# A mixture of experts on one core: the second product in three products of 16 bit halves

## The edit

w2 is loaded where it can be split in place like w1 and w3, and split into halves scaled by a power of two. ScalarE takes the sum of squares of each expert's w2, and the scale is worked out together with that of w1 and w3. The low halves of all weights are made by VectorE, in one operation each (scale, then subtract the high half), in the loop that builds the one-hot rows; GpSimd makes none, and ScalarE no scaled copy. In the experts h is evicted as a 16 bit high half by ScalarE and a low half by VectorE, and the second product is the sum of three products of halves.

```diff
 # sync engine, gpsimd (route)
+                sp.wait_ge(padded, 1)
                 for e in range(E):
-                    sp.dma_start(W2[:, e, 0:HC - 1, :], ...).then_inc(w_in, 16)
-                    sp.dma_start(W2[0:HL, e, HC - 1, :], ...).then_inc(w_in, 16)
-                sp.wait_ge(w_in, 16 * 2 * E)
+                    sp.dma_start(W2X[:, 2 * e + 1:2 * e + 3]..., ...).then_inc(w2_in[e], 16)
+                    sp.dma_start(W2X[0:HL, 2 * e + 2, HK - 1, :], ...).then_inc(w2_in[e], 16)
+                g.memset(W2X[:, 2::2, HK - 1, :], 0.0).then_inc(padded, 1)
-                for m in range(2 * E):
-                    g.wait_ge(hi_r, 2 * (m + 1))
-                    g.tensor_tensor(WS[:, m, LO], WX[:, m + AHEAD], WS[:, m, HI], ALU.subtract).then_inc(lo_r, 1)
-                g.wait_ge(lo_r, 2 * E)
 # vector (route), ahead of the softmax
-                v.tensor_reduce(bound[:], big[:, :, 0], X, ALU.max).then_inc(bound_r, 1)
+                v.tensor_reduce(bound[:, 0:1], big[:, :, 0], X, ALU.max).then_inc(bound_r, 1)
+                v.wait_ge(squared2, E)
+                v.tensor_reduce(bound[:, 1:2], big2[:, :, 0], X, ALU.add).then_inc(bound_r, 1)
                 v.wait_ge(bound_ps, 1)
+                v.tensor_reduce(peak[:], ps[0:1, BND, 0:P], X, ALU.max).then_inc(bound_r, 1)
+                v.wait_ge(bound_ps, 2)
...
+                v.tensor_copy(hscale[:].bitcast(I32), bits[3][:, 1:2]).then_inc(aggr, 1)
...
+                v.tensor_copy(yscale[:].bitcast(I32), bits[2][:, 0:1]).then_inc(aggr, 1)
 # vector (route), the one-hot loop
+                def w_lo(m):
+                    v.wait_ge(hi_r, m + 1)
+                    v.scalar_tensor_tensor(WS[:, m, LO], WX[:, m + AHEAD], wscale[:, 0:1], WS[:, m, HI], ALU.mult, ALU.subtract).then_inc(lo_r, 1)
+                def w2_lo(m):
+                    v.wait_ge(hi2_r, m + 1)
+                    v.scalar_tensor_tensor(W2S[:, m, LO], W2X[:, m + 1], wscale[:, 1:2], W2S[:, m, HI], ALU.mult, ALU.subtract).then_inc(lo2_r, 1)
                 for t in range(NT):
+                    if t % 2 == 0:
+                        w_lo(t // 2)
+                    else:
+                        w2_lo(t // 2)
 # scalar (route)
+                for e in range(E):
+                    s.wait_ge(w2_in[e], 32)
...
+                    s.activation(squares, W2X[:, 2 * e + 1:2 * e + 3]..., ACT.Square, accum_out=big2[:, e]).then_inc(squared2, 1)
                 for m in range(2 * E):
                     if m >= AHEAD:
                         s.wait_ge(lo_r, m - AHEAD + 1)
-                    s.activation(WS[:, m, HI], WX[:, m + AHEAD], ACT.Copy, scale=wscale[:]).then_inc(hi_r, 1)
-                    s.activation(WX[:, m + AHEAD], WX[:, m + AHEAD], ACT.Copy, scale=wscale[:]).then_inc(hi_r, 1)
+                    s.activation(WS[:, m, HI], WX[:, m + AHEAD], ACT.Copy, scale=wscale[:, 0:1]).then_inc(hi_r, 1)
+                    w2_hi(m)     # W2S[:, m, HI] <- W2X[:, m + 1] * wscale[:, 1:2], after lo2_r >= m
 # tensor (experts)
                 def shrink(i, e):
-                    for k in range(HC):
-                        m = pe.matmul(ps[:, AY, 0:C], hT[0:rows[k], k], W2[0:rows[k], bass.ds(e, 1), k, :]...)
+                    terms = [(k, px, pw) for px, pw in ((HI, HI), (HI, LO), (LO, HI)) for k in range(HC)]
+                    pe.wait_ge(y_cp, i + 1)
+                    pe.wait_ge(ht_hi, 2 * (i + 1))
+                    for n, (k, px, pw) in enumerate(terms):
+                        if n == 2 * HC:
+                            pe.wait_ge(ht_lo, 2 * (i + 1))
+                        m = pe.matmul(ps[:, AY, 0:C], hT[:, px, k], W2S[:, bass.ds(2 * e + k // HK, 1), pw, k % HK, :]...)
 # scalar (experts)
                 def turned(i):
                     s.wait_ge(ht_ps, i + 1)
-                    s.activation(hT[:, 0:4], ps[:, AT]..., ACT.Copy).then_inc(ht_cs, 1)
+                    for n, (a, b) in enumerate(((0, 4), (4, HC))):
+                        s.activation(hT[:, HI, a:b], ps[:, AT + n, 0:(b - a) * P]..., ACT.Copy).then_inc(ht_hi, 1)
                 with s.Fori(1, NTS) as i:
+                    turned(i - 1)
                     s.wait_ge(h_r, 2 * i)
                     silu(i)
-                    turned(i - 1)
 # vector (experts)
                 def turned(i):
                     v.wait_ge(ht_ps, i + 1)
-                    v.tensor_copy(hT[:, 4], ps[:, AT + 1, 0:P]).then_inc(ht_cp, 1)
-                    v.tensor_copy(hT[0:HL, 5], ps[0:HL, AT + 1, P:2 * P]).then_inc(ht_cp, 1)
+                    for n, (a, b) in enumerate(((0, 4), (4, HC))):
+                        v.wait_ge(ht_hi, 2 * i + n + 1)
+                        v.tensor_tensor(hT[:, LO, a:b], ps[:, AT + n, 0:(b - a) * P]..., hT[:, HI, a:b], ALU.subtract).then_inc(ht_lo, 1)
```

More of the change, by code:

```diff
@@ L25 @@
 HL = H - (HC - 1) * P
+HK = HC // 2
 KR = 3 * D + 2
@@ L644, in phase_c, with route @@
         expert = sb("expert", [1, NTS], I32, c)
[L647 to L652, removed]
+        with ExitStack() as wts:
+            WX = sb("WX", [P, 2 * E + AHEAD, CK, H], F32, wts)
+            WS = WX[:].rearrange("p m k h -> p (m k h)").bitcast(F16).rearrange("p (m a k h) -> p m a k h", a=2, k=CK, h=H)
+            unscale = sb("unscale", [P, 1], F32, wts)
+            W2X = sb("W2X", [P, 2 * E + 1, HK, C], F32, wts)
+            W2S = W2X[:].rearrange("p m k c -> p (m k c)").bitcast(F16).rearrange("p (m a k c) -> p m a k c", a=2, k=HK, c=C)
+            hscale = sb("hscale", [P, 1], F32, wts)
+            yscale = sb("yscale", [P, 1], F32, wts)
+            route(nc, sb, sem, ps, ident, rwt, X1, st, mv, gate, source, target, expert, WX, WS, unscale, W2X, W2S, hscale, yscale, w1, w2, w3, normed)
+            experts(nc, sb, sem, ps, ident, source, target, expert, WS, unscale, W2S, hscale, yscale, normed, expert_out)
         combine(nc, sb, sem, ps, ident, X1, gate, expert_out, out_v)
-def route(nc, sb, sem, ps, ident, rwt, X1, st, mv, gate, source, target, expert, WX, WS, unscale, W2, w1, w2, w3, normed):
+def route(nc, sb, sem, ps, ident, rwt, X1, st, mv, gate, source, target, expert, WX, WS, unscale, W2X, W2S, hscale, yscale, w1, w2, w3, normed):
     with ExitStack() as c:
@@ L660, in route @@
         big = sb("big", [P, 2 * E, 1], F32, c)
-        bound = sb("bound", [P, 1], F32, c)
-        power = sb("power", [P, 4], F32, c)
-        wscale = sb("wscale", [P, 1], F32, c)
+        big2 = sb("big2", [P, E, 1], F32, c)
+        bound = sb("bound", [P, 2], F32, c)
+        peak = sb("peak", [1, 1], F32, c)
+        power = sb("power", [P, 4, 2], F32, c)
+        wscale = sb("wscale", [P, 2], F32, c)
         rs = sb("rs", [P, NT, 1], F32, c)
@@ L687, in route @@
         spare = xt[:, 1, 1]
+        squares = WX[:, 0:AHEAD].rearrange("p m k h -> p (m k h)")[:, 0:HC * C]
         RING = XR - 2
@@ L693, in route @@
         number_i, slot_i, part_i = small[:, 4].bitcast(I32), small[:, 5].bitcast(I32), small[:, 6].bitcast(I32)
-        w_in, cst, late, stat, aggr, var_r, std_r, xn, t_ps, t_cp, l_ps, ex, mx, ch, masks, ranks, hot, listed = [sem("r_" + n, c) for n in (
-            "w_in", "cst", "late", "stat", "aggr", "var", "std", "xn", "t_ps", "t_cp", "l_ps", "ex", "mx", "ch", "masks", "ranks", "hot", "listed")]
-        sized, bound_r, bound_ps, scaled, hi_r, lo_r = [sem("r_" + n, c) for n in ("sized", "bound_r", "bound_ps", "scaled", "hi_r", "lo_r")]
+        cst, late, stat, aggr, var_r, std_r, xn, t_ps, t_cp, l_ps, ex, mx, ch, masks, ranks, hot, listed = [sem("r_" + n, c) for n in (
+            "cst", "late", "stat", "aggr", "var", "std", "xn", "t_ps", "t_cp", "l_ps", "ex", "mx", "ch", "masks", "ranks", "hot", "listed")]
+        sized, bound_r, bound_ps, scaled, hi_r, lo_r, padded, hi2_r, lo2_r, squared2 = [sem("r_" + n, c) for n in (
+            "sized", "bound_r", "bound_ps", "scaled", "hi_r", "lo_r", "padded", "hi2_r", "lo2_r", "squared2")]
+        w2_in = [sem(f"r_w2_in{e}", c) for e in range(E)]
         x_out = [sem(f"r_x_out{i}", c) for i in range(4)]
@@ L714, in _ @@
                             sp.dma_start(normed_v[:, i * XO:(i + 1) * XO], XH[:, i * XO % XR:i * XO % XR + XO]).then_inc(x_out[i], 16)
+                sp.wait_ge(padded, 1)
                 for e in range(E):
-                    sp.dma_start(W2[:, e, 0:HC - 1, :], w2[e, 0:(HC - 1) * P, :].rearrange("(k p) c -> p k c", p=P)).then_inc(w_in, 16)
-                    sp.dma_start(W2[0:HL, e, HC - 1, :], w2[e, (HC - 1) * P:H, :]).then_inc(w_in, 16)
-                sp.wait_ge(w_in, 16 * 2 * E)
+                    sp.dma_start(W2X[:, 2 * e + 1:2 * e + 3].rearrange("p m k c -> p (m k) c")[:, 0:HC - 1], w2[e, 0:(HC - 1) * P, :].rearrange("(k p) c -> p k c", p=P)).then_inc(w2_in[e], 16)
+                    sp.dma_start(W2X[0:HL, 2 * e + 2, HK - 1, :], w2[e, (HC - 1) * P:H, :]).then_inc(w2_in[e], 16)
             @block.gpsimd
             def _(g):
+                g.memset(W2X[:, 2::2, HK - 1, :], 0.0).then_inc(padded, 1)
```

(91 more changed lines are left out.)

## The program it belongs to

```python
# x: (1, 256, 64, 64); 4096 tokens of 256 channels; 8 experts, 2 per token, hidden size 682
x = x + conv_attention(ln_c(x))              # not touched by the change
t = tokens(x)
flat = ln_t(t)                               # (4096, 256)
probs = softmax(flat @ router_w.T)
top_p, top_i = top_k(probs, 2)
gates = top_p / (sum(top_p) + 1e-9)
h1 = einsum('nc,ehc->neh', flat, w1)
h3 = einsum('nc,ehc->neh', flat, w3)
h = silu(h1) * h3
y = einsum('neh,ech->nec', h, w2)            # the second product
out = t + sum over the two experts of gates * y
```

## The kernel as it stood

| what | us |
|---|---|
| median of 3 runs (2088.72 to 2089.42) | 2089.05 |
| profiled execution, its own time | 2086.12 |
| its span in the profile | 2084.3 |
| TensorE, VectorE, ScalarE, GpSimd busy | 1841.8, 1521.7, 1232.5, 235.4 |
| one tile of the experts' loop (start of L1012 at 1790.26 to its next start at 1797.50) | 7.24 |
| TensorE busy from 1560 to 2000, at granted clock 1.00 | 440.00 |
| TensorE busy from 1390 to 1450, at granted clock 0.50 | 2.63 |
| VectorE busy from 1400 to 1450 | 48.93 |
| DMA share of 1390 to 1400, 1400 to 1410, 1410 to 1420 | 1.10, 0.43, 0.00 |
| start of the softmax (L790), of the one-hot loop (L876) on VectorE | 1397.21, 1459.90 |

### Its profile

One profiled execution on the slowest core, in us unless ns is written; L12 is line 12 of the kernel. 1 busy time (PEld: TensorE's weight loads), 2 busy tenths in 40 slices (PEclk: granted clock), 3 DMA queues, 4 the chain that ended last, 5 costly groups with the idle time before them and its releaser, 6 DMA issues. The chain is left out here.

```text
span 2084.3 us, 45892 instructions
## 1 busy us (share of the span) xinstructions
PE 1841.8 (88%) x17492; PEld 898.3 (43%) x17493; DVE 1521.7 (73%) x1587; ACT 1232.5 (59%) x1517; POOL 235.4 (11%) x217
## 2 busy tenths in 40 slices
PE   7985999998999999999999999760799999999973
PEld 3442333333323333333333233360666666666641
DVE  6675999898998998988989989879633333333334
ACT  2443998897988988979979889536012211122112
POOL 5001000000000000000000000017022222222221
PEclk9998999999999999999999999855699999999985
DMA  1222000000000000000000000190011111111126
GB/s 51 61 66 58 15 9 9 19 3 20 9 9 13 9 10 12 9 10 19 2 20 10 10 12 9 55 349 0 11 36 38 37 36 35 35 38 38 35 76 188
DMA packets 54849, 77.20 MB, mean 37 GB/s; under 512 B 9120, under 2 KB 39408, under 8 KB 54672
## 3 DMA queue, kind: packets, MB, share of 16 engines
q1 hardware_dynamic: 45120, 47.21, 7.8%
q0 software_dynamic: 9552, 27.54, 4.3%
HBM read 44.04 MB, written 17.69 MB: 30 GB/s over the span
## 5 line engine op out<-in xcount | busy, mean ns | idle before, releaser
L621 DVE TENSOR_TENSOR sums<-sums,Pb 128x2048 f32<-128x2048 f32 x432 | 989.3, 2290 | 75.3 <-ACT Pb L564 61.2
L564 ACT ACTIVATE Pb<-ps 128x1024 f32<-128x1024 f32 x1024 | 959.3, 1056 | 82.4 <-PE ps L442 50.6
L442 PE MATMUL ps<-Q,K 98*32 98x512 f16 x8216 | 542.5, 384 | 74.2 <-ACT Pb L564 56.3
L451 PE MATMUL ps<-Pb,V 128*32 128x512 f32 x4096 | 532.7, 596 | 0.0
L442 PEld LDWEIGHTS ps<-Q,K 98*32 98x32 f16 x8216 | 180.9, 96 | 568.3 <-ACT Pb L564 382.9
L1043 ACT ACTIVATE sg<-ps,unscale 128x512 f32<-128x512 f32 (+1 forms) x142 | 69.6, 541 | 411.9 <-PE ps L998 411.9
L998 PE MATMUL ps<-WX,xt 128*128 x1704 | 272.2, 309 | 3.9 <-issue 2.0
L1012 PE MATMUL ps<-W,hT 128*128 (+1 forms) x852 | 209.6, 388 | 0.9 <-ACT hT L1048 0.9
L998 PEld LDWEIGHTS ps<-WX,xt 128*128 128x128 f16 x1704 | 147.1, 97 | 131.1 <-issue 29.2
L451 PEld LDWEIGHTS ps<-Pb,V 128*32 128x32 f32 x4096 | 124.7, 112 | 105.7 <-issue 1.9
L1012 PEld LDWEIGHTS ps<-W,hT 128*128 128x128 f32 (+1 forms) x852 | 150.6, 190 | 39.0 <-issue 24.7
(11 more groups left out here) (192 smaller groups left out, 1351.6 us busy)
## 6 DMA issues: line engine op xcount, KB each, us to landing
WX<-in_w SPq DMA_DIRECT2D x16, 682.0 KB, 10.7
Y<-expert_out POOLq DMA_DIRECT2D x16, 512.0 KB, 5.7
K<-kl SPq DMA_DIRECT2D x96, 64.0 KB, 2.0
Q<-X SPq DMA_DIRECT2D x192, 32.0 KB, 1.8
W<-in_w SPq DMA_DIRECT2D x8, 640.0 KB
xin<-in_x SPq DMA_DIRECT2D x8, 512.0 KB, 3.8
xres<-in_x SPq DMA_DIRECT2D x8, 512.0 KB, 3.9
normed<-XH SPq DMA_DIRECT2D x4, 1024.0 KB, 14.5
```

The lines of the kernel that those rows point to most:

```text
L442: m = pe.matmul(ps[r * D:(r + 1) * D, score_banks(h) + b], K8[0:KR, f * HALF + j, t * P + r * D:t * P + (r + 1) * D], Q8[0:KR, f, j, :], s ...
L451: m = pe.matmul(ps[j * D:(j + 1) * D, bank(f)], V[:, t, (f * HALF + j) * D:(f * HALF + j + 1) * D], Pb[:, i % NP, j], start=t == 0, stop=t ...
L564: s.activation(Pb[:, i % NP, 2 * a:2 * a + 2], ps[:, at:at + 2], ACT.Exp).then_inc(expd, 1)
L621: v.tensor_tensor(sums[:, f], sums[:, f], Pb[:, i % NP], ALU.add).then_inc(v_sum, 1)
```

## Measured

Change in run time: -1.5%.

The changed kernel takes 2056.99 us (median of 4 runs, 2054.31 to 2059.90) against 2088.89 us for the kernel before in the same comparison: a ratio of 0.985, 95% interval 0.9833 to 0.9868: 1.5% less, clear of the noise. Its profiled execution has a span of 2052.5 us, against 2084.3.

What follows compares the result with a forecast made beforehand. The experts were taken as bounded by TensorE, the routing stage before them by VectorE. 2089 minus 53 (tiles) plus 15 (routing) gave about 2051 us, range 2034 to 2068; faster 0.91, same 0.02, slower 0.07.

Steps and rivals of the forecast that it cites:

- the routing stage: Stage before the experts, bounded by VectorE: softmax later, chain behind it faster, one-hot loop longer; net about 15 us longer.
- TensorE's price: Experts' second product: eighteen 16 bit products of 256 columns at 0.43 ns a column, about 1.96 us, 0.92 less a tile.
- The fear that short products with a weight load each cannot be issued faster than 0.16 us apart: Experts' second product: it keeps 2.88 us, only the routing's loss stays, time 2104 us; slower was given 0.07.
- The loop of waits: Experts' tiles: h's transposes, evictions, silu, gating, next x's splits, first expansion take about 6.5 us, over TensorE's 6.32.
- the tile of 6.48 us for all 70: Experts' loop: each tile takes 6.48 us instead of 7.24, saving 0.76 us a tile.
- the tiles' term: Experts' loop: 0.76 us saved a tile, 53 us over 70 tiles.
- a softmax 14 us later: Routing: w2's sizing waits for its load, near 1404, and a last square; with longer scaling, softmax starts about 14 us later.
- The relief from GpSimd: Routing: without GpSimd's 16 subtractions, VectorE's operations of 256 elements drop from 2.88 to 0.42 us; some 37 us back.
- The low halves on VectorE: One-hot loop, which the experts wait for: 16 times 1.5 and 16 times 0.85 us, 38 us more.

## Afterwards

### Why the prediction was right, but for the length of a tile

The forecast was 2051 us, from 53 us won over the experts' tiles and 15 lost in the routing stage ahead of them. Measured are 2056.99 us against 2088.89 before. The main cause is the one that was named: the second product took 12 passes of 32 bit data, 2.88 us a tile of TensorE, which had no gap in this loop, and takes 18 products of 16 bit halves in 1.96 us. A tile fell from 7.24 to 6.555 us on the mean, 47.2 us over 69 tiles. The routing stage gave 17.3 us of that back.

**TensorE's price was right.** The first layer's 16 bit products ran at 0.43 ns a column before the change, which made 1.96 us for 18 products of 256 columns. With the splits of the next x moved ahead of the gating, so that nothing else holds the loop, the eighteen take 1.96 us from 1704.80 to 1706.76, and a tile 6.31 us against the 6.32 forecast. The fear that short products with a weight load each cannot be issued faster than 0.16 us apart did not come true.

**The loop of waits was right.** The forecast saw that h's transposes, its eviction, the silu, the gating, the splits of the next x and the next expansion close a loop of about 6.5 us. With only six of the eighteen products TensorE stood idle 1.24 us a tile, waiting for the splits of x, and each tile still took 6.42 us. So of the 0.92 us by which the second product became shorter, 0.82 arrive at most.

**The step that failed is the tile of 6.48 us for all 70.** The branch of TensorE's loop was not in it. After the change every second tile, the one with a branch back of TensorE's loop in it, took 6.69 us on the mean and the others 6.42; before, all took 7.24, so that the branch was hidden. With the loop written out to ten tiles for one branch, one tile in ten was long and the time fell to 2047.94 us. Thus the tiles' term was 47 instead of 53 us. It came as near as that in part by luck: the loop of waits, at 6.42 instead of 6.48 us, would have given 57 us over 69 tiles, and the branch took back 9. The branch is exposed only now, behind a second product of 1.96 instead of 2.88 us. That the shorter product leaves TensorE's instruction stream too little lead to cover it is argued, not shown; with six products, where TensorE waits 1.24 us for VectorE, it is hidden again.

**The routing stage came out near its sum, by the causes given.** Forecast were a softmax 14 us later, 37 us saved in VectorE's chain behind it and 38 us more in the loop that builds the one-hot rows. Measured are 14.9, 37.1 and 39.5.

- VectorE waits 11.76 us for ScalarE's last sum of squares of w2, which waits for the load (each of the last squares starts 0.3 to 0.6 us after the one before has ended, when its w2 is in); the chain from there to the softmax grew from 1.98 to 4.56 us, by a second trip over TensorE and some operations of 0.15 us.
- The relief from GpSimd is real, and it is GpSimd: with its 16 subtractions and ScalarE's scaled copies put back, the chain took 62.5 us instead of 25.6 and the kernel 2069.09 us; beside a scaled copy alone an operation of two inputs still took 0.42 us. An operation of two inputs on VectorE took 2.88 us beside a subtraction and 0.42 without, a reduction of one input took 0.42 in either case; one with a scalar for its second operand went from 0.29 to 2.75. That is as the Trainium skill has it (SBUF — State Buffer, "Who interferes with whom"): a VectorE instruction with two SBUF inputs contends with a GpSimd instruction that reads SBUF (the core's on-chip memory), a reduction on this chip does not, and operations with a scalar can, when they run in a mode that takes both ports. The trace agrees on the first two with the 2.88 and 0.42 us above; that an operation with a scalar was held it shows too (2.75 us), in which mode that one ran it does not.
- The low halves on VectorE stand in the loop that the experts wait for. One of w1 or w3 holds it for 1.56 us to the start of the next operation, one of w2 for 0.93: 16 of each make 39.8 us, and the loop grew by 39.5. Their busy time, 26.7 and 16.8 us, is a little more, since the ends overlap with what follows.

With the low halves of w1 and w3 moved to VectorE and the second product left in 32 bit, the kernel took 2073.64 us. So the relief, less the halves' own time, is 14.3 us of the gain; the second product brings the rest, 17.6 us: 47 in the tiles less some 29 in sizing and splitting w2. The other large differences between the two profiles (3.5 us less in the attention, 2.4 us more in the last stage) are in code that did not change, and kernels that share this code differ by as much.

### What to carry to other kernels

When the engine that bounds a loop is relieved, work out the next loop of waits through the other engines before counting the gain: here it took over at 6.42 us, 0.11 above TensorE's own 6.31, and moving the two splits of x ahead of the gating took it off the path. A loop's branch that cost nothing behind a second product of 2.88 us cost some 0.28 us an iteration behind one of 1.96; writing the loop out to ten tiles took 7.7 us off the tiles. The two were not tried together. Before giving GpSimd a share of VectorE's work, look at how long VectorE's operations with two inputs take beside it: 16 subtractions on an engine that was busy for 11% of the span made VectorE's chain 37 us longer.

### What was not expected of the hardware

TensorE's branch back made every second tile some 0.27 us longer in a loop in which the profile has TensorE busy for 98% of the time (295.31 of 300 us from 1600 to 1900). The busy share hid both the branch and the loop of waits: the eighteen products are shown as 2.13 us busy even where the next product starts 1.96 us after the first of them, and with twelve of them left out the tile was no shorter than the short ones. And one of GpSimd's subtractions, of 2.85 us, held even a copy of 128 by 16 elements for nearly its whole length (2.62 us with the subtractions put back, 0.18 without).
